# The product of the masked rows formed one slot later in a pipelined scan kernel

**Profile.** One profiled execution on the slowest core, in us unless ns is written; L12 is line 12 of the kernel. 1 busy time (PEld: TensorE's weight loads), 2 busy tenths in 40 slices (PEclk: granted clock), 3 DMA queues, 4 the chain that ended last, 5 costly groups with the idle time before them and its releaser, 6 DMA issues.

```text
span 577.4 us, 6481 instructions
## 1 busy us (share of the span) xinstructions
PE 498.6 (86%) x1555; PEld 240.2 (42%) x1555; DVE 546.2 (95%) x1004; ACT 375.4 (65%) x663; POOL 470.0 (81%) x446
## 2 busy tenths in 40 slices
PE   4889679867887999889997999989997999888892
PEld 3334224323343445354443545354444544344661
DVE  6599999999999999989999999999999999999686
ACT  2977763778458655947677846957676756561573
POOL 6187886798689968799898999899898997978543
PEclk9989999999999999979999999989997999799997
DMA  4251231123212322122221131212222222100001
GB/s 98 56 188 53 99 119 70 42 75 110 74 73 75 105 78 67 43 73 76 74 92 56 59 111 49 84 67 91 74 91 75 64 97 68 65 1 0 20 18 38
DMA packets 27589, 41.43 MB, mean 72 GB/s; under 512 B 5718, under 2 KB 19232, under 8 KB 27552
## 3 DMA queue, kind: packets, MB, share of 16 engines
q1 hardware_dynamic: 26752, 40.75, 21.5%
q10 hardware_dynamic: 800, 0.27, 0.2%
HBM read 38.65 MB, written 2.36 MB: 71 GB/s over the span
## 4 chain that ended last, share of the span: by engine, by line
PE 38%; DVE 20%; issue 17%; ACT 14%; POOL 8%; DMA 1%; DVEq 0%; ACTq 0%; POOLq 0%
PE y_ps L1470 14%; DVE h L1120 11%; PE w_ps L1337 7%; ACT decay L854 5%; DVE bu_ps L1112 4%; POOL prod L654 3%; PE w_ps L1402 2%; PE w_ps L1423 2%; PE w_ps L1451 2%; PE b_ps L1461 2%; POOL hm L641 2%; PE y_ps L1395 1%; DVE st L1026 1%; ACT L854 1%; PE w_ps L1379 1%
## 5 line engine op out<-in xcount | busy, mean ns | idle before, releaser
L654 POOL TENSOR_TENSOR prod<-h,csb 128x1024 f32<-128x1024 f32 x128 | 301.6, 2358 | 45.0 <-issue 29.3
L1470 PE MATMUL y_ps<-prod,ident 128*128 128x512 f32 x512 | 248.4, 611 | 2.1 <-DVE yg L1057 1.1
L854 ACT ACTIVATE decay<-dt,nega 128x512 f32<-128x512 f32 x256 | 168.1, 715 | 9.1 <-DVE h L1120 8.8
L1470 PEld LDWEIGHTS y_ps<-prod,ident 128*128 128x128 f32 x512 | 100.6, 197 | 90.2 <-issue 82.5
L1112 DVE TENSOR_TENSOR bu_ps<-b_ps,dx 128x512 f32<-128x512 f32 x128 | 86.5, 676 | 2.7 <-PE b_ps L1461 2.1
L1112 DVE TENSOR_TENSOR b_ps<-b_ps,dx 128x512 f32<-128x512 f32 x128 | 88.0, 688 | 0.3 <-POOL dx L598 0.3
L1120 DVE TENSOR_TENSOR_SCAN h<-decay,carry,bu_ps 128x512 f32<-128x512 f32 x64 | 81.3, 1271 | 0.0
L1120 DVE TENSOR_TENSOR_SCAN h<-decay,carry,b_ps 128x512 f32<-128x512 f32 x64 | 80.3, 1254 | 0.0
L1120 DVE TENSOR_TENSOR_SCAN h<-decay,bu_ps 128x512 f32<-128x512 f32 x64 | 77.4, 1210 | 0.1
L1461 PE MATMUL b_ps<-S,sel 99*128 99x512 bf16 x126 | 50.1, 398 | 30.6 <-DVE h L1120 29.0
L1120 DVE TENSOR_TENSOR_SCAN h<-decay,b_ps 128x512 f32<-128x512 f32 x64 | 76.4, 1194 | 0.0
(11 more groups left out here) (222 smaller groups left out, 672.2 us busy)
## 6 DMA issues: line engine op xcount, KB each, us to landing
csb<-c_rows SPq DMA_DIRECT2D x64, 512.0 KB, 3.6
xa<-in_L_attn_x_dram SPq DMA_DIRECT2D x8, 256.0 KB, 5.0
xres<-in_L_attn_x_dram SPq DMA_DIRECT2D x8, 256.0 KB, 4.7
out_dram<-ob SPq DMA_DIRECT2D x6, 256.0 KB, 2.5
out_dram<-ob SPq DMA_DIRECT2D x4, 128.0 KB, 1.8
win_n<-in_L_attn_W_in_dram ACTq DMA_DIRECT2D x1, 256.0 KB, 4.2
c_rows<-coef SPq DMA_DIRECT2D x8, 32.0 KB, 1.6
w<-in_L_ffn_W_dram SPq DMA_DIRECT2D x3, 48.0 KB
```

The lines of the kernel that those rows point to most:

```text
L654: last = nc.gpsimd.tensor_tensor(prod[:, u % RING, :, :], h[:, u % RING, :, :], cbc, ALU.mult)
L854: nc.scalar.activation(decay[:, place, i, :], dt[:, par, i, :], ACT.Exp, scale=nega[:, i, u:u + 1]).then_inc(s["decay_ready"], 1)
L1470: last = nc.tensor.matmul(y_ps[i][:, :], ident[:, :], prod[:, u % RING, i, :], start=(u == 0), stop=(u == NS - 1))
```

**Timings so far.**

| what | value |
|---|---|
| time, median of 3 runs | 579.89 us (579.4 to 581.43) |
| profiled execution | 579.15 us, span 577.4 us, granted TensorE clock 0.965 |
| VectorE busy | 546.2 us, 95% |
| TensorE busy | 498.6 us, 86% |
| GpSimd busy | 470.0 us, 81% |
| ScalarE busy | 375.4 us, 65% |
| GpSimd product `prod` (L654) | 128 times, 2358 ns each |
| GpSimd roots of one chunk, with the small operations around them (L605 to L610) | 326.32 to 328.25 us in one step |

**Task.**

```python
xn = x * rsqrt(mean(x * x) + EPS) * g                  # of layernorm(x)
x_s, z = split(xn @ W_in.T)
xc = silu(causal_conv(x_s) + conv_b)
B, C, log_dt = split(xc @ W_x.T)                       # 16, 16, 1
dt = softplus(log_dt @ W_dt.T + b_dt)
h = exp(dt * A) * h + dt * B * xc                      # scan over the sequence, 16 states
y = (sum_s(h * C) + xc * D) * silu(z)
x = x + layernorm(residual + y @ W_out.T)
# second block, on xf = layernorm(x)
xm = mix(xf)                                           # three neighbours
h = xm @ W1[p] + b1[p];  paths = h @ W2[p] + b2[p]     # nine paths p
idx = argmax(tanh(xm @ Wo1 + bo1) @ Wo2 + bo2)
out = x + layernorm(layernorm(xf + paths[idx]) * gamma + beta)
```

**Modification.** In PLAN, for steps 0 to 6: TensorE's `w2a` goes from slot 9 to 10 and `w2b` from slot 10 to 11, there between `ld` and `c1_tr`. VectorE's `c2_zstats` goes from slot 12 to 13, GpSimd's `c2_rs` from 12 to 14 and `c2_gb` from 14 to 15, with `dx` staying in 13, and ScalarE's `c2_n3` from 14 to the end of 15, behind `c2_tanh` and `w1_0`.

```diff
@@ "pe" @@
                 ["a_tr"],
+                [],
                 ["w2a"],
-                ["w2b"],
-                ["ld", "c1_tr"],
+                ["ld", "w2b", "c1_tr"],
                 ["mix"],
@@ "act" @@
                 ["c2_xm"],
-                ["c2_n3"],
-                ["c2_tanh", "w1_0"],
+                [],
+                ["c2_tanh", "w1_0", "c2_n3"],
@@ "dve" @@
                 ["c1_xstats"],
                 [],
                 [],
+                [],
                 ["c2_zstats"],
-                [],
                 [],
                 [],
@@ "pool" @@
                 ["S"],
                 [],
-                ["c2_rs"],
-                ["dx"],
-                ["c2_gb"],
                 [],
+                ["dx"],
+                ["c2_rs"],
+                ["c2_gb"],
```

**Outcome.** Slower: a run takes 1.4% more time than it did.

The changed kernel took 587.61 us (median of 6 runs, 584.02 to 590.41), the kernel before 579.64 us beside it (6 runs, 577.4 to 581.43): ratio 1.0139, 95% interval 1.0088 to 1.0191. It is slower, by more than was forecast. In a second set it took 588.63 us against 579.76: 1.0135 (1.0092 to 1.0177).

What follows compares the result with a forecast made beforehand. The prediction took VectorE, 95% busy, to bound the kernel, with GpSimd as second cost. A net loss of 2.9 us over four changed steps, all else unchanged, stood behind its 582.4 us, range 578.0 to 586.0.

Steps and rivals of the forecast that it cites:

- most likely slower: Sign of the whole change: slower by over 0.3% at chance 0.55, within 0.3% at 0.28, faster by over 0.3% at 0.17.
- the step that the forecast worked out: One changed step in which S was to end at 321.36 us; its statistics were to start about 1.2 us later.
- Only VectorE's idle time can be won, 4.5 us at most.: In the changed steps, VectorE's waits: 2.6 us for the product, part of 2.1 for rows of B, 0.3 for dx.
- The product lands about 2.2 us behind the end of S, and VectorE waits about 1 us again.: On TensorE behind the matmul on S: product near 323.6 us, VectorE at its new place near 322.6, waiting about 1 us.
- The roots, gamma and beta end later on GpSimd, and the statistics start about 1.2 us later in that step, which holds the wait for the product inside it.: GpSimd's list in one changed step: ends near 340.9 us instead of 338.16, so VectorE's statistics start about 1.2 us later.
- A lower clock of TensorE: In the changed step, TensorE, idle 3 us ahead of S, might return at the lower clock, lengthening VectorE's wait; no size.
- The four steps cost 1.2, 0.5, 0.6 and 0.6 us, 2.9 net.: Net loss over the four changed steps: 1.2 us in one, 0.5 in an odd chunk, 0.6 in each of two.
- The rest is unchanged, the tail too.: Outside the changed steps: slots, operations and busy time stay the same otherwise, and the tail is unchanged; no cost counted.

**Why the prediction had the right side and too small a size.**

The forecast was 582.4 us, 578.0 to 586.0, most likely slower; the kernel takes 587.6.

The main cause of the loss is the place of the second half of the product on TensorE, behind the matmul on S, a tile that GpSimd makes and for which TensorE had to wait 1.9 us. Put ahead of it, with all else as changed, the kernel took 581.7 us, 0.3% above the kernel before instead of 1.4%. With TensorE's whole list as before it took 580.1 us. It shows most clearly in the step that the forecast worked out, measured from one gate (VectorE's multiplication of a chunk's output by z) to the next. It took 67.8 us in each of the four traces, of three kernels, with the product behind the matmul on S, and 65.4 to 65.9 us in the four, of four kernels, with it ahead.

GpSimd's later list is a second, smaller cause. With the roots, the normalization, gamma and beta put back earlier, and the product left where the change put it, the kernel took 584.0 us. With the roots put behind dx, the other two earlier, and the product ahead of the matmul on S, it took 576.7, where the product's place alone gave 581.7.

**Only VectorE's idle time can be won, 4.5 us at most.** The runs agree. VectorE's busy time is 546.2 us before and 547.1 after, what changed is mostly what it waits for, and the fastest kernel built here takes 3.0 us less than the one before.

**The product lands about 2.2 us behind the end of S, and VectorE waits about 1 us again.** Right in mechanism and near in size: in that step S ended at 323.76 us and the addition began at 325.97, 0.86 us late, and in a second trace 0.47 us late. In the four changed steps the waits for the product were 1.9 us in the first trace and 0.6 in the second.

**The roots, gamma and beta end later on GpSimd, and the statistics start about 1.2 us later in that step, which holds the wait for the product inside it.** This is the step that failed. Measured from the gate at the start of the step, the statistics came 59.6 us behind it before and 62.0 in both traces of the changed kernel, 2.4 us later and not 1.2. The forecast took GpSimd to work without a gap and to end 2.7 us later, so that whatever VectorE lost to TensorE on the way would be absorbed. GpSimd ended 3.9 us later. It sat idle 1.7 us ahead of gamma, for a normalization that stood behind tanh on ScalarE, which waited 2.85 us for TensorE. Where the product goes ahead of the matmul on S, GpSimd does work without a gap, ends 2.0 us later, and the statistics come 0.5 us later. So the late TensorE moved the very end that was to hide it, and the waits added up.

The waits for rows of B in that step were not in the sum at all, 1.3 us in the first trace and 1.7 in the second. The transposes and the mix stand behind the moved product, and the row of B for the last slot behind the mix. With them, in both traces, the step holds 3.3 us of waits against 1.2 before. A lower clock of TensorE, which the forecast named without a price, was there too: 0.50 while the transposes ran, 1.0 us against 0.6. It is not the main part, for the kernel with the product ahead and the roots, the normalization, gamma and beta earlier had the same low clock there and took 65.5 us for the step.

**The four steps cost 1.2, 0.5, 0.6 and 0.6 us, 2.9 net.** The last three had no working behind them. The four measured 2.4, 1.4, 0.5 and 0.3 us in the first trace, 4.55 in all, and 2.4, -0.25, 0.5 and 0.3 in the second, which again is 2.9. That this sum meets the forecast is luck, as its parts do not. Added to the 579.9 us of before, 2.9 would also give 582.8, not 582.4.

**The rest is unchanged, the tail too.** The plan of the tail is; its time was not, and by the first trace this term, put at nothing, is the larger part of the miss. Of the 9.0 us between the two profiled spans 4.2 lie outside the changed stretch, 2.8 of them in the tail, in these ten microseconds, where the columns are the stretch, its length, the busy time (and count) of TensorE, its weight loads, VectorE, ScalarE and GpSimd, the granted clock, the share of the DMA engines and GB/s. First before, then changed:

```profile
542.88:552.88 10.00, 8.56 (x48) 6.33 (x46) 5.83 (x25) 5.93 (x17) 2.84 (x8) 1.00 0.01 2
```

```profile
549.09:559.09 10.00, 8.82 (x36) 6.61 (x34) 3.30 (x16) 4.47 (x13) 2.87 (x8) 0.66 0.01 2
```

Both start 10 us behind the first gate of the tail. With a granted clock of 0.66 instead of 1.00 TensorE got through 36 matmuls where it did 48, and VectorE's one long wait there grew from 3.8 to 6.6 us. Another 1.35 us lie ahead of the first gate, where VectorE's wait for dt from ScalarE was 3.5 us instead of 2.3.

**What stays open.** Two traces of the changed kernel put its excess over the traced run before at 9.0 us (a run of 588.2 us) and 4.2 us (its fastest, 583.4). Its slowest runs, above 590 us, were not traced. From the first gate to the first of the tail the kernel before took 441.5 us and the changed one 446.3 and 444.3, so the share of the changed steps is 2.8 to 4.85 us. The kernel with the roots, the normalization, gamma and beta put back earlier has as long a stretch there (446.9 us) and a median of 584.0, almost 4 us lower. Where the remaining 3 to 5 us of the changed kernel's median lie is not shown. The tail at a lower clock, as in the first trace, may be part of them, but it does not go with the product's place alone: it took 44.6 to 47.3 us in the four traces with the product behind the matmul on S and 44.0 to 45.3 in the four others.

**What to carry to other kernels.**

When a piece is moved on an engine that works in order, ask what it stands behind in its new place, and what then stands behind it: ahead of a wait that the engine has anyway it is free, behind it it delays all that follows (here 587.6 against 581.7 us for one swap in a list). Delays on several engines may be taken as overlapping only if their ends do not depend on the same late piece; follow each back to its releaser before one is counted as hiding another. Undo each of two causes by itself and both together: here the swap gave 581.7 us, the three pieces put back earlier 584.0, and only both together, at 576.7, came out clearly below the 579.8 of the kernel before. And compare single steps over all traces, not only the whole: the step worked out above repeated within 0.1 us in all four traces with the late product, where two traces of one kernel differed by 2.0 us between the first gate and the tail.

**What the runs showed of the hardware.**

The same twelve matmuls of the tail (L1586) took 1.58 us in the trace of before and 2.77 in that of the changed kernel. The granted clock was 1.00 up to 10 us behind the first gate of the tail in both and then 0.66 over the next 10 us in one only. It went from the upper level (2.4 GHz) to the lower (1.2 GHz), where it stayed from 12 to 18 us behind the gate, and back; TensorE had done the same work in the same order, with idle gaps of at most 1.1 us. The Trainium skill, page "TensorE: Matmul & The Clock Gate", Part 1 (The HAM clock gate), says that the clock is gated by how busy the array has recently been, and that the watching window is free-running, so that it does not start anew with the kernel. The two tails, alike in their work and unlike in the clock, agree with that: the same stretch of work can cost more in one execution than in another. In the six other traces the tail, whose plan is the same in all, took 44.0 to 47.3 us, at a mean clock of 0.66 to 1.00 in that same window.
